# A windowed-attention block with a small FFN: the up projection moved into the next step, the first layer norm applied channels first

### What is the reference?

```python
mod = (silu(c) @ wmod).reshape(8, 6, 1, -1)           # sa, ca, ga, sb, cb, gb per batch row
h = layernorm(x) * (1 + ca) + sa
q, k, v = split(h @ w_qkv.T)                          # 16 heads of 32
o = windowed_attention(q, k, v)                       # causal, window 256, plus the first 16 keys
x = x + ga * (o @ w_out.T)
h = layernorm(x) * (1 + cb) + sb
s = h @ Win + bin_                                    # 64 values per token: the "up projection"
g = (relu(s[..., None] * W1 + b1) * W2).sum(-1) + b2  # 16 hidden units per value
x = x + gb * (g @ Wout + bout)
```

### What does the change do?

In the code, three things. UP leaves the end of the step and stands between the halves of the next step's OP0; the relus and accumulations of the hidden layer, G, DN0 and DN1 move with it, and DN0 comes after OP1. T1a, T1b and X1 go: the chunk is loaded a second time, channels first (`xt`, from an input `x_t` laid out by the host), and multiplied and shifted by DVE (Z0 to Z3) with the layer norm's two figures per token, which lie along the free dimension there. These figures get there by way of DRAM: POOL puts 1/std and mean/std into `scale2`, DVE transposes it in blocks of 32 (Y), SP writes four pieces to `scr_s`, waits, and reads them back spread to all partitions (`spread`). ACT then applies the modulation from SBUF (M0, M1). The sums' order becomes OP0, OP1, DN0, DN1; the two banks get eight and six items per step.

By the same sharing out, items end in these slots (before, after): OP0 2, 5; UP 31, 2; QK0 6, 8; QK1 9, 10; G 8, 13; OP1 14, 15; DN0 13, 17; V1 17, 18; DN1 16, 21; QK2 22, 24; V2 25, 26; T2a 26, 29; T2b 29, 30; QK3 30, 31.

```diff
-DENSE = [("OP0", 4, 86), ("QK0", 8, 43), ("QK1", 4, 43), ("G", 1, 53), ("QK1", 4, 43), ("OP1", 2, 86), ("DN0", 1, 86),
-         ("OP1", 2, 86), ("V1", 2, 86), ("DN1", 1, 86), ("V1", 2, 86), ("QK2", 4, 43), ("T1a", 1, 44), ("QK2", 4, 43),
-         ("V2", 2, 86), ("T1b", 1, 44), ("V2", 2, 86), ("QK3", 2, 43), ("T2a", 1, 44), ("QK3", 3, 43), ("T2b", 1, 44),
-         ("QK3", 3, 43), ("UP", 4, 43)]
-BANKS = (("OP0", "QK1", "DN0", "V1", "T1a", "V2", "T2a", "T2b"), ("QK0", "G", "OP1", "DN1", "QK2", "T1b", "QK3", "UP"))
+DENSE = [("OP0", 2, 86), ("UP", 4, 43), ("OP0", 2, 86), ("QK0", 8, 43), ("QK1", 8, 43), ("OP1", 2, 86), ("G", 1, 53),
+         ("OP1", 2, 86), ("V1", 2, 86), ("DN0", 1, 86), ("V1", 2, 86), ("QK2", 2, 43), ("DN1", 1, 86), ("QK2", 6, 43),
+         ("V2", 4, 86), ("QK3", 2, 43), ("T2a", 1, 44),
+         ("QK3", 3, 43), ("T2b", 1, 44), ("QK3", 3, 43)]
+BANKS = (("OP0", "QK1", "G", "V1", "DN1", "V2", "T2a", "T2b"), ("UP", "QK0", "OP1", "DN0", "QK2", "QK3"))
-RELU_AT = [0, 1, 1, 2, 3, 4, 5, 5]
-ACC_AT = [1, 2, 2, 4, 4, 5, 6, 6]
+RELU_AT = [3, 3, 4, 5, 5, 6, 7, 8]
+ACC_AT = [4, 4, 5, 6, 6, 8, 8, 9]
 ACT_SLOTS = at_slots(*((END[x], x) for x in ORDER if x[0] in "TQV"),
+                     *((RELU_AT[j], f"U{j}") for j in range(8)), *((25 + 2 * h, f"M{h}") for h in range(2)))
-                     (9, "LN1"), (13, "X1"), (aside(END["OP1"] + 2), "LN2"), (aside(END["OP1"] + 5), "X2"))
+                     (9, "LN1"), (12, "Y"), *((z, f"Z{j}") for j, z in enumerate((18, 18, 24, 24))),
+                     (aside(END["OP1"] + 2), "LN2"), (aside(END["OP1"] + 5), "X2"))
...
+        EPI = ["UP", "OP0", "G", "OP1", "DN0", "DN1", "T2a", "T2b", "UP_", "G_", "DN0_", "DN1_"]
...
+                sp.wait_ge(ht_ready, staged)
+                sp.dma_start(xt[:, :, :], x_t[bass.ds(ahead2, 1), :, :, :].rearrange("c p k n -> p (c k) n")).then_inc(xt_loaded, 16)
                 sp.wait_ge(s_ready, scored)
...
+                sp.wait_ge(scaled, turned)
+                for b in range(4):
+                    sp.dma_start(scr_s[:, b * DH:(b + 1) * DH], scale2t[b * DH:b * DH + 4, :]).then_inc(scale_out, 16)
+                sp.wait_ge(scale_out, chained)
+                row = scr_s.rearrange("v p -> (v p)").rearrange("(o n) -> o n", o=1)
+                sp.dma_start(spread[:, :, :].rearrange("p v n -> p (v n)"), row.to_broadcast([P, 2 * CH])).then_inc(spread_in, 16)
                 sp.wait_ge(add_done, summed)
...
+            def deviations(s):
+                wait_apart(pool, (ln_pool, norm_val((s, 2), LN_POOL, LN_POOL)))
+                pool.tensor_copy(scale2[:, 0:2], rs[:, 6, :])
+                pool.tensor_tensor(scale2[:, 2:4], mv[:, :, 0], rs[:, 6, :], ALU.mult).then_inc(scaling, 1)
...
+                elif name[0] == "M":
+                    half, d_col = int(name[1]), act.snap(s.d_col())
+                    wait_apart(act, (z_done, s.n(4, 3 + half)))
+                    for kd in range(2 * half, 2 * half + 2):
+                        ins = act.activation(ht[:, s.k, kd, :], xt[:, kd, :], ACT.Identity,
+                                             bias=modt[:, SA, kd, bass.ds(d_col, 1)], scale=modt[:, CA, kd, bass.ds(d_col, 1)])
+                    if half:
+                        ins.then_inc(ht_ready, 1)
...
-                elif name == "X1":
-                    normalized((s, 2), xn1, xin[:, s.k, :, :], s.ready("OP0"))
+                elif name[0] == "Z":
+                    which, half = divmod(int(name[1]), 2)
+                    if which == 0:
+                        dve.wait_ge(xt_loaded, s.n(16, 16))
+                        dve.wait_ge(spread_in, s.n(16, 16))
+                    else:
+                        dve.wait_ge(z_done, s.n(4, 1 + half))
+                    part = xt[:, 2 * half:2 * half + 2, :]
+                    dve.tensor_tensor(part, part, spread[:, which, :].unsqueeze(1).to_broadcast([P, 2, CH]),
+                                      (ALU.mult, ALU.subtract)[which]).then_inc(z_done, 1)
+                elif name == "Y":
+                    wait_apart(dve, (scaling, s.n(1, 1)))
+                    dve.transpose(scale2t[:, :], scale2[:, :]).then_inc(scaled, 1)
...
                     if name == "QK0":
-                        pe.wait_ge(*s.taken("T1b", 1))
+                        pe.wait_ge(ht_ready, s.n(1, 0) + CREDIT_H)
                     elif name == "UP":
-                        pe.wait_ge(*s.taken("T2b"))
+                        pe.wait_ge(*s.taken("T2b", 1))
```

More of the change, by code:

```diff
@@ L70, in at_slots @@
     return table
-RELU_AT = [0, 1, 1, 2, 3, 4, 5, 5]
-ACC_AT = [1, 2, 2, 4, 4, 5, 6, 6]
-SUMS = ("OP0", "DN0", "OP1", "DN1")
+RELU_AT = [3, 3, 4, 5, 5, 6, 7, 8]
+ACC_AT = [4, 4, 5, 6, 6, 8, 8, 9]
+SUMS = ("OP0", "OP1", "DN0", "DN1")
 def aside(i):
@@ L154, in attention_block @@
         tmp = sb("tmp", [P, 2, D])
+        xt = sb("xt", [P, KD, CH])
+        scale2 = sb("scale2", [P, DH])
+        scale2t = sb("scale2t", [P, DH])
+        spread = sb("spread", [P, 2, CH])
         xn = sb("xn", [P, 2, D])
-        xn1 = sb("xn1", [P, 2, D])
         stats = sb("stats", [P, 2, 6])
@@ L204, in attention_block @@
         keys_moved, prefix_moved = sem("keys_moved"), sem("prefix_moved")
+        xt_loaded, scale_out, spread_in = sem("xt_loaded"), sem("scale_out"), sem("spread_in")
+        scaling, scaled, z_done, ht_ready = sem("scaling"), sem("scaled"), sem("z_done"), sem("ht_ready")
         ln_dve, ln_pool, xn_ready = sem("ln_dve"), sem("ln_pool"), sem("xn_ready")
@@ L240, in item @@
                 bk = 0 if name in BANKS[0] else 1
-                return bk, self.n(PER_BANK, PRO[bk] + BANKS[bk].index(name) - PER_BANK * back)
+                return bk, self.n(PER_BANK[bk], PRO[bk] + BANKS[bk].index(name) - PER_BANK[bk] * back)
             def ready(self, name, back=0):
@@ L308, in attention_block @@
         W_LOADS = 14
-        CONST = 19
+        CONST = 20
         ZEROED = CONST + 2
-        EPI = ["OP0", "G", "OP1", "DN0", "DN1", "T2a", "T2b", "UP", "G_", "DN0_", "DN1_"]
+        EPI = ["UP", "OP0", "G", "OP1", "DN0", "DN1", "T2a", "T2b", "UP_", "G_", "DN0_", "DN1_"]
         def epi_item(name):
             i = EPI.index(name)
-            return i % 2, PER_BANK * NC + PRO[i % 2] + i // 2
+            return i % 2, PER_BANK[i % 2] * NC + PRO[i % 2] + i // 2
         def epi_ready(name):
@@ L586, in job @@
             def job(s, name):
-                if name in ("T1a", "T1b", "T2a", "T2b"):
-                    d_col, o_col = act.snap(s.d_col()), act.snap(s.o_col())
+                if name in ("T2a", "T2b"):
+                    o_col = act.snap(s.o_col())
                     bk = s.item(name)[0]
                     wait_apart(act, s.ready(name))
-                    if name[1] == "1":
-                        modulate(d_bank[bk], ht[:, s.k, :, :], "ab".index(name[2]), SA, CA, d_col, dense_free[bk])
-                    else:
-                        modulate(d_bank[bk], h2t, "ab".index(name[2]), SB_, CB_, o_col, dense_free[bk])
+                    modulate(d_bank[bk], h2t, "ab".index(name[2]), SB_, CB_, o_col, dense_free[bk])
+                elif name[0] == "M":
[6 more added lines that the diff above has]
+                        ins.then_inc(ht_ready, 1)
                 elif name in ("V1", "V2"):
@@ L607, in job @@
                     if j == 0:
-                        act.wait_ge(*s.taken("UP", 1))
+                        act.wait_ge(*s.taken("UP"))
                     elif j >= 4:
@@ L648, in _ @@
             tail(last, 0)
-            act.wait_ge(*last.taken("UP", 1))
+            act.wait_ge(*epi_taken("UP"))
             hidden(last)
@@ L868, in epi_hidden, with epi_up @@
                 dve.tensor_scalar(gt[0:M, :], d_bank[bk][0:M, 0:CH], b2c, None, ALU.add).then_inc(dense_free[bk], 1)
+            def epi_up(name):
+                dve.wait_ge(*epi_ready(name))
+                bk = epi_item(name)[0]
+                dve.tensor_scalar(st[:, :], d_bank[bk][:, 0:CH], binc, None, ALU.add).then_inc(dense_free[bk], 1)
+            epi_up("UP")
             normalize(last, 0)
@@ L907, in _, with transpose_xn @@
             columns(4, 3)
-            def transpose_xn(bk, half, xn=xn):
+            def transpose_xn(bk, half):
                 for i in range(2):
@@ L1056, in dense @@
                     elif name[0] == "T":
-                        pe.wait_ge(xn_ready, s.n(4, 8 if name[1] == "2" else 6))
+                        pe.wait_ge(xn_ready, s.n(2, 6))
                     elif name == "DN0":
                         pe.wait_ge(*s.taken("G"))
-                if name in ("T1a", "T2a", "T1b", "T2b"):
-                    ins = transpose_xn(bank_, "ab".index(name[2]), xn if name[1] == "2" else xn1)
+                if name in ("T2a", "T2b"):
+                    ins = transpose_xn(bank_, "ab".index(name[2]))
                 elif name.startswith("QK"):
@@ L1104, in _ @@
                 elif name in ("T2a", "T2b"):
```

(4 more changed lines are left out.)

40 lines of the change are left out of this document (24 added, 16 removed).

### What did one profiled run look like?

One profiled execution on the slowest core, in us unless ns is written; L12 is line 12 of the kernel. 1 busy time (PEld: TensorE's weight loads), 2 busy tenths in 40 slices (PEclk: granted clock), 3 DMA queues, 4 the chain that ended last, 5 costly groups with the idle time before them and its releaser, 6 DMA issues.

```text
span 3861.8 us, 128502 instructions
## 1 busy us (share of the span) xinstructions
PE 3715.6 (96%) x45209; PEld 2413.1 (62%) x45209; DVE 2210.2 (57%) x7648; ACT 2397.9 (62%) x6846; POOL 1482.7 (38%) x4039
## 2 busy tenths in 40 slices
PE   8999999999999999999999999999999999999997
PEld 6666666666666666666666666666666666566664
DVE  4555565565565565555555655655655655555554
ACT  2666656666566666666666666666666666566664
POOL 3343333343343443433433433434433434334333
PEclk9999999999999999999999999999999999999998
DMA  4111111111111111111111111111111111111110
GB/s 153 43 37 35 35 52 35 35 46 35 42 45 36 35 38 49 35 35 40 40 42 35 46 35 35 52 35 35 43 44 35 41 40 35 42 46 35 35 41 28
DMA packets 103417, 161.76 MB, mean 42 GB/s; under 512 B 14081, under 2 KB 46849, under 8 KB 102738
## 3 DMA queue, kind: packets, MB, share of 16 engines
q1 hardware_dynamic: 102738, 153.05, 12.2%
HBM read 84.31 MB, written 34.64 MB: 31 GB/s over the span
## 4 chain that ended last, share of the span: by engine, by line
PE 91%; ACT 4%; issue 4%; ACTq 0%; POOL 0%; DMA 0%; DVE 0%; POOLq 0%; SPq 0%; DVEq 0%
PE d_bank L920 23%; PE pt_bank L1009 13%; PE d_bank L928 12%; PE s_bank L952 9%; PE d_bank L924 9%; PE pv_bank L1038 9%; PE d_bank L931 4%; PE d_bank L913 3%; PE pv_bank L1041 3%; PE d_bank L938 3%; ACT probs L558 2%; PE pt_bank L1019 1%; PE d_bank L935 1%; ACT ht L536 1%; ACT kw L550 1%
## 5 line engine op out<-in xcount | busy, mean ns | idle before, releaser
L621 ACT ACTIVATE pts<-pt_bank 128x512 f32<-128x512 f32 (+1 forms) x1024 | 594.9, 581 | 1219.0 <-PE pt_bank L1009 1207.5
L920 PE MATMUL d_bank<-ht,wqkv 128*128 128x256 f32 x4160 | 1093.8, 384 | 1.3 <-issue 1.3
L491 POOL TENSOR_SCALAR_AFFINE_SELECT pts<-pts 128x256 f32<-128x256 f32 x896 | 366.2, 409 | 1810.9 <-ACT pts L621 1810.9
L558 ACT ACTIVATE probs<-probs,negm 128x272 f32<-128x272 f32 (+1 forms) x2052 | 1035.4, 507 | 0.7 <-DVE negm L765 0.6
L747 DVE COPY_PREDICATED s_bank<-beyond,s_bank 128x512 f32<-128x512 int8 x448 | 311.9, 696 | 1152.8 <-PE s_bank L952 1152.8
L920 PEld LDWEIGHTS d_bank<-ht,wqkv 128*128 128x128 f32 x4160 | 714.3, 191 | 171.3 <-issue 84.7
L765 DVE CUSTOM_DVE_ANT_0 probs<-s_bank,mask_none 128x272 f32<-128x272 f32 x1664 | 637.3, 437 | 56.9
L1009 PEld LDWEIGHTS pt_bank<-ident,probs 128*128 128x128 f32 x3968 | 470.6, 141 | 315.7 <-issue 206.2
L1009 PE MATMUL pt_bank<-ident,probs 128*128 128x128 f32 x3968 | 619.7, 277 | 26.7 <-issue 17.9
L493 POOL TENSOR_SCALAR_AFFINE_SELECT pts<-pts 128x256 f32<-128x256 f32 x1024 | 438.3, 428 | 276.0 <-ACT pts L621 276.0
L924 PE MATMUL d_bank<-wqkv,ht 128*128 128x512 f32 x1032 | 529.8, 606 | 0.0
(11 more groups left out here) (100 smaller groups left out, 3791.7 us busy)
## 6 DMA issues: line engine op xcount, KB each, us to landing
xin<-in_x SPq DMA_DIRECT2D x66, 512.0 KB, 4.8
x<-in_x SPq DMA_DIRECT2D x66, 512.0 KB, 3.7
out<-x SPq DMA_DIRECT2D x66, 512.0 KB, 2.8
kw<-kw SPq DMA_DIRECT2D x64, 512.0 KB, 4.2
gab<-scr_g SPq DMA_DIRECT2D x8, 512.0 KB, 4.4
wqkv<-in_w_qkv_t SPq DMA_DIRECT2D x1, 3072.0 KB, 20.9
wo<-in_wmod SPq DMA_DIRECT2D x1, 1024.0 KB, 5.4
x<-in_wmod SPq DMA_DIRECT2D x1, 1024.0 KB, 7.6
```

The lines of the kernel that those rows point to most:

```text
L491: pool.affine_select(out=pair[:, :, FAR, :], in_=pair[:, :, DIAG, :], compare_op=ALU.is_ge, fill=0.0, base=-1, pattern=[[0, 2], [-1, P]], ...
L558: act.activation(probs[:, h, lo:KEPT], probs[:, h, lo:KEPT], ACT.Exp, scale=-1.0, bias=negm[:, tile, h:h + 1], accum_out=sums[:, tile, h:h ...
L621: act.activation(pts[:, h:h + 2, lo:3, :], pt_bank[:, :].rearrange("p (a b n) -> p a b n", a=2, b=2)[:, :, lo - 1:2, :], ACT.Copy).then_in ...
L920: return pe.matmul(bk[:, gi * CH:(gi + 1) * CH], wqkv[:, k, col:col + P], ht[:, par, k, :], start=k == 0, stop=k == KD - 1)
```

### How long did it take before?

| | |
|---|---|
| three runs, us | 3853.53, 3866.16, 3867.83; median 3866.16 |
| the profiled execution, us | 3863.52, its span 3861.8 |
| mean granted TensorE clock | 0.991 of full speed |
| a steady step, us | 58.74 |

### Faster or slower?

Faster: a run takes 3.5% less time than it did.

The changed kernel takes 3727.32 us (median of 4 runs, 3726.02 to 3730.37); the kernel before, run beside it, brings its median to 3862.6. The ratio is 0.9653, 95% interval 0.9632 to 0.9675: 135 us faster. The forecast was 3734 in a range of 3680 to 3795. The profiled execution of the changed kernel took 3730.37, its span is 3728.6.

What follows compares the result with a forecast made beforehand. PE's program order was taken to set the end. Terms sum to 2.13 us per step, times 64 is 136.3, less 4 for the ends: 132.3 off the 3861.8 span, giving 3734 us, range 3680 to 3795.

Steps and rivals of the forecast that it cites:

- 2, UP's wait: PE at UP: its wait for ACT to evict QK3's bank goes once UP follows two OP0 atoms; 1.48 us saved per step.
- 3, slot 26: PE's pause before slot 26's transposes goes, as one QK2 eviction replaces T1b's two ahead of ACT's copy; 0.31 us saved.
- 4, slot 10: New PE pause in slot 10: QK0's eviction and U7 stand ahead of ACT's copy to `tails`; costs 0.35 us, bounds 0 and 0.6.
- 5, T2b: PE waits at T2b for ACT to empty bank 0 of T2a, now one slot before; costs 0.28 us, bounds 0 and 0.5.
- 6, switches: PE: G no longer splits QK1, UP no longer straddles the scores; fewer shape switches save 0 to 0.4 us, taken as 0.1.
- Part 8: Figures' way through DRAM lands 12.8 to 17.6 us after slot 10's start; Z0 may start until 19.2; cost 0.
- Part 7: Work beside PE: ACT even, DVE gains Z0 to Z3, at most 2.8 us per step; cost 0 on PE.
- A: No new pauses in slot 10 or at T2b, switches at 0.4: 3.06 us saved per step, 3674 us; chance 0.15.
- B: ACT backs up in slots 24 to 31, T2b waits 1 us more: 1.1 us saved per step, 3798 us; chance 0.11.
- C: UP's 1.48 us pause only moves, to OP0 behind T2b; new pauses double: 3869 us, no change; chance 0.05.
- D: Figures reach Z0 in slot 18 late, over 19.2 us after slot 10, delaying the maxima: some 4195 us; chance 0.08.
- E: PE has room after all, so removing the transposes brings nothing: 1.26 us saved per step, 3790 us; chance 0.03.

Runs made afterwards that it cites:

- experiment 2: Changed kernel with eight transposes of the identity added ahead of QK2, in its bank, with nothing waiting on them: 3766.65 us, ratio 0.9749.
- experiment 5: Changed kernel with the last relu U7 one ACT slot later, behind the copy to `tails`, and its addition one slot later: 3704.5 us, ratio 0.9596.
- experiment 6: Changed kernel with transposes T2b one QK3 atom later on PE: 3712.61 us, ratio 0.9619.
- experiment 1: Kernel before with UP, hidden layer and sums' order moved as in the change, first layer norm still on PE: 3762.81 us, ratio 0.9743.
- experiment 11: Changed kernel with U7 one slot and T2b one atom later, plus POOL's addition of DN1 in slot 24 instead of 22: 3691.25 us, ratio 0.9562.
- experiment 8: Changed kernel with Y moved from slot 12 to 18, right ahead of Z0: 4143.5 us, ratio 1.0737.
- experiments 9: Changed kernel with Y moved from slot 12 to 16, behind OP1's eviction: 3760.71 us, ratio 0.9746.
- 10: Changed kernel with Y in slot 16 and POOL's addition of DN1 in slot 24 instead of 22: 3729.94 us, ratio 0.9659.
- 3: Changed kernel with UP back at the step's end and relus in their old slots, rest of the change kept: 3853.67 us, ratio 0.9981.
- experiment 7: Changed kernel with both U7 one slot later on ACT and T2b one QK3 atom later on PE: 3685.77 us, ratio 0.9542.

### Why was the prediction right, and where it was not?

The mechanism and the sum held. Per steady step, in us saved:

| part | predicted | measured | from |
|---|---|---|---|
| 1, T1 off PE | 0.87 | 0.87 | experiment 2 |
| 2, UP's wait | 1.48 | 1.58 |; the wait gone after |
| 3, slot 26 | 0.31 | 0.36 |; the pause gone after |
| 4, slot 10 | -0.35 | -0.41 | experiment 5 |
| 5, T2b | -0.28 | -0.21 | experiment 6 |
| 6, switches | 0.10 | 0.12 | below, another place |
| sum | 2.13 | 2.31 | step: 58.74 - 56.39 = 2.35 |

**What parts 2 to 5 left out is the restart.** Work behind a pause is slower at first: UP took 1.06 to the scores' start where other work takes 0.96 there, and transposes take 0.49 or 0.50 instead of 0.44. I counted the idle time alone, 0.05 to 0.10 too little each time. In part 5 the pause itself was priced too high, 0.28 for 0.15.

**Part 6** came out near its value by luck, from a place that it didn't name. In the kernel before, the tail of slot 17 starts late behind DN1: its one atom takes 0.93 instead of 0.86, and the tail's first transpose 0.16 instead of 0.11. PE's timeline before, with the copy that ACT makes out of `pt_bank` there, and PE's in the same place after:

```profile
1854.20 0.60 ACT L621 ACTIVATE pts<-pt_bank 128x512 f32<-128x512 f32 x1 [2.42 <-PE pt_bank L1009]
1853.93 1.02 PE L938 MATMUL d_bank<-wout,gt 65*128 65x512 f32 x2
1854.86 0.33 PE L1017 MATMUL pt_bank<-ident,ppack 128*128 128x128 f32 x1
1855.02 0.38 PE L1019 MATMUL pt_bank<-ident,rrep 128*128 128x128 f32 x2
```

```profile
1673.07 1.88 PE L977 MATMUL d_bank<-wqkv,ht 128*128 128x512 f32 x4
1674.79 0.27 PE L1070 MATMUL pt_bank<-ident,ppack 128*128 128x128 f32 x1
1674.90 0.38 PE L1072 MATMUL pt_bank<-ident,rrep 128*128 128x128 f32 x2
```

The 0.12 is gone in the new order. UP alone (experiment 1) has two such places per step, and then its step comes out too: 58.74 - 1.58 - 0.36 + 0.12 = 56.92. The tail overwrites `pt_bank`, and it starts 0.06 behind the end of that copy (1854.80); in experiment 1 the two late tails start 0.05 behind it (1642.42 and 1685.20). In the changed kernel two atoms lie ahead of the tail, and the copy ends 0.84 before it. So ACT's copy is what the traces point to; no run moves it by itself.

**All 64 steps alike** was wrong, and hid the first error. Steady steps save 2.35, but the first of a row only 1.43 (54.82 to 53.39), for the 0.97 pause of experiment 11, and the last, with the turn, 1.29 on average (61.70 to 60.41), as PE's wait at the seven turns grew from 17.9 to 22.8 us. The span fell by 133.2; with 3.4 us for the longer end (part 10 said 4; from the last `values` to the end 50.4 instead of 47.0) that is 136.6, or 2.13 per step on average, the forecast's figure by errors that cancel: by luck. Some 2.3 us of it lie ahead of the first step, whose move of the keys comes at 73.63 instead of 75.93 us (72.9 to 76.9 in the other runs); without them it is 2.10. Of the 6.7 us between 3734 and 3727, some 3.6 are that the kernel before has a median of 3862.6 over four runs and not 3866.2.

**Part 8**: the way round took 11.7 us, under its lower end of 12.8. The four stores were issued in 1.29 us, 0.32 each (I had up to 0.67), and the spread follows 2.2 us after the first was issued, where I had let a store land in 2.0 behind all four issues. The bound for Z0, 19.2, is 19.1 by experiment 8. "Each us beyond costs 1 us" failed: the pause cost that, and the clock's fall behind it 0.7 more per us in the step shown. Nor is everything under 19.2 free: at 18.4 it cost 0.5 us per step, by way of POOL's addition and slot 26 (experiments 9 and 10). **Part 7**: Z takes 0.73 us each, just over the bound of 0.69 for the row it was priced by the earlier trace rows; it is hidden, as said.

**The rivals.** A falls, since both new pauses are there; B falls in the steady step, as T2b waits 0.15 and no more; C falls, as OP0 doesn't wait. D's mechanism is real (experiment 8, and 3 by another job), but its point, 19.1 us, lies 7.4 us behind the figures' landing at 11.7. E falls by experiment 2: weight loads show 64% of the span, and eight more transposes still cost all of their time. The Trainium skill, "Trainium Kernel Development and Optimization", section Performance Expectations, takes that share, and not the matmuls' busy time, as a good metric for how close a kernel is to roofline. By experiment 2 the share does not measure what room PE has in this kernel's order; the time from start to start does.

### What carries over to other kernels?

Where one engine sets the end, price it from start to start of its rows, pause and restart included, and look for each moved job at what now stands ahead of a copy that the engine waits for: two small moves, one job by a slot and one by an atom, gave 1.1% more. A plan that derives one job's slot from another's end carries jobs along that the change never meant; read the whole new plan, not only the edited lines. A transfer has slack until the last reader of what follows it in its engine's queue is late, and between "covered" and "late" there may be a smaller loss, where the delay brings two jobs of other engines together.

### What had not been expected of the hardware

DVE and POOL hold each other up, and the order of two starts 0.14 us apart decides by how much: a copy of 128x256 took 0.29 or 1.36 us. A PE pause of 2.75 or 4.12 us was followed by a granted clock of 0.50 for some 3 to 6 us, which made the 4.20 us pause one of 7.10; pauses of 0.97 and 1.31 were not. The turns of the loop pay this too, in the kernel before as in the changed one: behind PE's pause of 3.45 us at 517.70 the changed kernel's clock is 0.50 for 5 us, and it falls at all seven turns, at six of the kernel before (pauses of 2.42 to 2.93), but at only four in experiment 7, where a pause of 2.85 had no fall behind it and one of 2.53 did. So the length of the pause alone does not tell. And the loop's turn took back most of what the first steps gained in experiment 11 (19.4 to 28.1 us of PE's waits in seven turns), with no releaser in the profile.
